# Macaron block with latent attention: weights folded from a casting DMA behind the first projection, output-side fold moved into the attention loop, value products of two full chunks together, softmax inverse split in two

### What is the reference?

```python
def ffn(x, weight, disha):                     # weight 1024x1024, disha 64x1024
    pooled = x.reshape(*x.shape[:-1], 1024 // 64, 64).sum(axis=-2)
    return x @ weight.T + pooled @ disha

def attn(x, ...):                              # 16 heads of 64, latent 32 per head
    q, k, v = heads(split(x @ c_attn_w.T + c_attn_b))
    q_lat, k_lat, v_lat = q @ q2l_w.T + q2l_b, k @ kv2l_w.T + kv2l_b, v @ kv2l_w.T + kv2l_b
    q_lat, k_lat = rope(q_lat), rope(k_lat)
    att = softmax(causal((q_lat @ wqk_w.T + wqk_b) @ k_lat.T / sqrt(32)))
    y = (att @ v_lat) @ l2o_w.T + l2o_b
    return y @ cproj_w.T + cproj_b

x = x + 0.5 * ffn(layernorm(x))
x = x + attn(layernorm(x))
x = x + 0.5 * ffn(layernorm(x))                # x: (32, 2048, 1024) float32
```

### What does the change do?

- Set-up: the 24 slabs of `w_attn` (and 8 of `cprojT`) are loaded by GpSimd's casting DMA straight to bf16, into tiles that are not in use yet, instead of as float32 by SyncE through `x_sb` and a cast on DVE or ACT each. The 12 folds of two slabs each stand behind the F1 units and the QK units of tile 0, each with one eviction on ACT (DVE and ACT shared them before).
- The fold of the output projection (CF, 8 units) and the constant row (CE, 2 units) leave the set-up. They become the "behind" work of step 1, evicted by DVE through banks 6 and 7.
- In the loop, for full chunks, the values' products of chunks c-1 and c (c odd) stand together behind the scores of chunk c+1; behind the scores between them none stand. The share of fill that each chunk gets is as before.
- The inverse of the row sums is split: the logarithm stays where both stood, the exponential (`rinv`) and the scaling of y stand one chunk later than each did.
- In the later tiles V 1 stands further ahead, between ap2 3 and T2 3.

```diff
@@ _ahead
     if n == 0:
         o += [("T2", 2), ("ap2", 3), ("T2", 3)]
         for m in range(8):
-            o += [("fold", m), ("QK", m)] + ([("R", m - 1)] if m > 0 else [])
+            o += [("QK", m)] + ([("fold", 8 + (m - 1) // 2)] if m % 2 else []) + ([("R", m - 1)] if m > 0 else [])
             o += [("NQ",)] if m == 5 else []
-        o += [("fold", 8), ("R", 7), ("fold", 9), ("NK",), ("fold", 10), ("MB",), ("fold", 11)]
-        o += [("V", j) for j in range(4)] + [("fold", f) for f in range(12, 16)] + [("ceff",)]
+        o += [("V", 0), ("R", 7), ("V", 1), ("NK",), ("V", 2), ("MB",), ("V", 3)]
+        for m, k in enumerate([k for k in o if k[0] == "F1"]):
+            o.insert(o.index(k) + 1, ("fold", m))
     else:
-        o += [("V", 0), ("T2", 2), ("ap2", 3), ("T2", 3)]
+        o += [("V", 0), ("T2", 2), ("ap2", 3), ("V", 1), ("T2", 3)]
...
+def _project():
+    return [("CF", 0, g, h) for g in range(4) for h in range(2)] + [("CE", 0, 0), ("CE", 0, 1)]
...
@@ _plan
     behind = [k for n in (_behind_of(s, nt, ns) if s >= 0 else []) for k in _behind(n)]
+    if s == (1 if nt >= 3 else 0):
+        behind = _project()
...
         if c == 0 and s > 0:
+            o.append(("rinv", s - 1, 3))
+        if c == (1 if nt >= 3 else 0) and s > 0:
             o.append(("ymul", s - 1, 3))
+        if c > 0 and ("PV", s, c - 1) not in o:
+            o.append(("PV", s, c - 1))
+            if c % n < 4 * t and c % n % 2 == 1:
+                o.append(("PV", s, c))
         if c > 0:
-            o.append(("PV", s, c - 1))
             if c % n == 0:
                 o.append(("end", s, c // n - 1))
             if c % n == 1 and c > n:
+                o.append(("rinv", s, c // n - 1))
+            if c % n == 2 and c > n:
                 o.append(("ymul", s, c // n - 1))
...
@@ sync_prog
         load_x(3)
-        for k in range(32):
-            slab(k)
...
         for i in range(4, min(NXA, NSUB)):
-            K.wait_ge(sy, "sync", caster(last[i])[1], ("cast", last[i]))
+            K.wait_ge(sy, "sync", "dve_done", ("me", i - 3))
             load_x(i)
...
@@ pool_prog
+        def load_slab(k):
+            src = d_wattn[128 * k:128 * k + 128, :] if k < 24 else d_cpT[128 * (k - 24):128 * (k - 24) + 128, :]
+            pool.dma_start(out=slab(k), in_=src).then_inc(
+                *K.up("w_in%d" % (k // 2) if k < 24 else "cp_in", ("slab", k // 2), 16))
+
+        K.wait_ge(pool, "pool", "me_in2", 0)
         load_xT(0)
+        K.wait_ge(pool, "pool", "me_in5", 0)
+        for k in range(24):
+            load_slab(k)
         for k in plan:
             if k[0] in ("st1", "st2", "st3"):
                 rstd(*k)
+            elif k == ("fold", 0, 8):
+                for i in range(24, 32):
+                    load_slab(i)
...
@@ pe_prog
         def fold(f):
+            bk = 2 + 2 * (f % 2)
+            K.wait_ge(pe, "pe", "w_in%d" % f, ("slab", f))
+            if f >= 2:
+                K.wait_ge(pe, "pe", "act_done", ("fold", f - 2))
+            else:
+                K.wait_ge(pe, "pe", "dve_done", "biases")
             for k in (2 * f, 2 * f + 1):
...
+                for c in range(8):
+                    mm = pe.matmul(PS[:, 512 * (bk + k % 2) + 64 * c:512 * (bk + k % 2) + 64 * c + 64],
+                                   slab(k)[:, 128 * c:128 * c + 128], bd_q if k < 8 else bd_kv, start=True, stop=True)
+            mm.then_inc(*K.up("pe_done", ("fold", f)))
+
+        def fold_cp(n, g, h):
+            bk = start_unit(("CF", n, g, h))
+            K.wait_ge(pe, "pe", "cp_in", ("slab", 15))
+            for o in range(2):
+                mm = pe.matmul(PS[64 * o:64 * o + 64, 512 * bk:512 * bk + 512], bd_l2o,
+                               slab(24 + 2 * g + o)[:, 512 * h:512 * h + 512], start=True, stop=True,
+                               tile_position=(0, 64 * o))
+            mm.then_inc(*K.up("pe_done", ("CF", n, g, h)))
+
+        def const_row(n, h):
+            bk = start_unit(("CE", n, h))
+            row = PS[0:1, 512 * bk:512 * bk + 512]
+            for k in range(8):
+                pe.matmul(row, l2ob8[:, k:k + 1], slab(24 + k)[:, 512 * h:512 * h + 512], start=(k == 0), stop=False)
             for g in range(4):
+                K.wait_ge(pe, "pe", "dve_done", ("ev", "CF", n, g, h))
+                mm = pe.matmul(row, bv4[:, g:g + 1], cp_w[:, 1024 * g + 512 * h:1024 * g + 512 * h + 512],
+                               start=False, stop=(g == 3))
+            mm.then_inc(*K.up("pe_done", ("CE", n, h)))
...
@@ act_prog
+        def logarithm(n, g):
+            K.wait_ge(act, "act", "pe_done", ("PV", n, (g + 1) * nchunk(n) - 1))
+            K.wait_ge(act, "act", "dve_done", ("y", n, g - 1) if g else ("y", n - 1, 3) if n else "smalls")
+            act.activation(r_sb[:], bank(5), AF.Ln).then_inc(*K.up("act_done", ("ln", n, g)))
+
         def inverse(n, g):
-            K.wait_ge(act, "act", "pe_done", ("PV", n, (g + 1) * nchunk(n) - 1))
-            K.wait_ge(act, "act", "dve_done", ("y", n, g - 1) if g else ("y", n - 1, 3))
-            act.activation(r_sb[:], bank(5), AF.Ln).then_inc(*K.up("act_done", ("ln", n, g)))
             K.wait_ge(act, "act", "act_done", ("ln", n, g))
             act.activation(r_sb[:], r_sb[:], AF.Exp, scale=-1.0).then_inc(*K.up("act_done", ("rinv", n, g)))
...
         def fold(f):
...
+            K.wait_ge(act, "act", "pe_done", ("fold", f))
+            act.activation(fold_dst(f), fold_src(f), AF.Copy).then_inc(*K.up("act_done", ("fold", f)))
```

More of the change, by code:

```diff
@@ L80 @@
          "cpb_in", "rope_in", "xt_in"]
-        + ["me_in%d" % i for i in range(8)]
+        + ["me_in%d" % i for i in range(8)] + ["w_in%d" % i for i in range(12)] + ["cp_in"]
         + ["xin%d" % i for i in range(NX)] + ["out%d" % i for i in range(NX)])
@@ L112, in _ahead @@
     elif n + 1 < ns:
-        for j, before in enumerate([("QK", n, 2), ("QK", n, 4), ("QK", n, 6), ("V", n, 1)]):
+        for j, before in enumerate([("QK", n, 2), ("QK", n, 4), ("QK", n, 6), ("V", n, 2)]):
             o.insert(o.index(before), ("st1", n + 1, j))
@@ L124, in _behind @@
     return [(k[0], n) + k[1:] for k in o]
-TENSOR = {"F1": 8, "QK": 8, "V": 8, "F2": 8, "CP": 5, "R": 3, "T2": 4, "T3": 4, "NQ": 1, "NK": 1}
+TENSOR = {"F1": 8, "QK": 8, "V": 8, "F2": 8, "CP": 5, "R": 3, "T2": 4, "T3": 4, "NQ": 1, "NK": 1, "CF": 3, "CE": 12}
 VECTOR = {"st1": 6, "st2": 6, "st3": 6, "ap2": 3, "ap3": 3, "F1": 3, "QK": 6, "V": 3, "CP": 3, "F2": 3,
-          "NQ": 3, "NK": 4, "MB": 2}
+          "NQ": 3, "NK": 4, "MB": 2, "CF": 3, "CE": 6}
 PARTS = {"F1": 4, "QK": 4, "V": 4, "F2": 4, "CP": 2}
+def _project():
+    return [("CF", 0, g, h) for g in range(4) for h in range(2)] + [("CE", 0, 0), ("CE", 0, 1)]
 def _split(o):
@@ L200, in _plan @@
     if s == ns:
-        return held + [("ymul", s - 1, 3)] + fill
+        return held + [("rinv", s - 1, 3), ("ymul", s - 1, 3)] + fill
     t = s % nt
@@ L331, in _lay_down, with slab @@
     PT4 = PT.ap().rearrange("p (b r t) -> p b r t", b=3, r=4)
-    disha = y_sb.bitcast(F32)
+    disha = lnT2.bitcast(F32)
     PS3 = PS.ap().rearrange("p (b w) -> p b w", b=8)
     PSB4 = PSB.ap().rearrange("p (b d w) -> p b d w", b=8, d=8)
-    wb = PT
+    cpb = lnT3.bitcast(F32)
+    def slab(k):
+        if k < 2:
+            return lnT3[:, 1024 * k:1024 * k + 1024]
+        if k < 6:
+            return PT[:, 1024 * (k - 2):1024 * (k - 2) + 1024]
+        if k < 12:
+            return y_sb[:, 1024 * (k - 6):1024 * (k - 6) + 1024]
+        if k < 14:
+            return q_sb[:, 2048 + 1024 * (k - 12):2048 + 1024 * (k - 12) + 1024]
+        if k < 16:
+            return sq_sb[:, 1024 * (k - 14):1024 * (k - 14) + 1024]
+        if k < 24:
+            kv, i = (k_sb, k - 16) if k < 20 else (v_sb, k - 20)
+            return kv[:, 2048 + 1024 * i:2048 + 1024 * i + 1024]
+        kv, i = (k_sb, k - 24) if k < 28 else (v_sb, k - 28)
+        return kv[:, 3 * 2048 + 1024 * i:3 * 2048 + 1024 * i + 1024]
     def bank(i, hi=512):
@@ L373, in emptied @@
         return "act_done" if k[0] == "R" else "dve_done", ("ev",) + k
-    UNITS = [k for k in plan if k[0] in ("F1", "T2", "CP", "T3", "QK", "R", "NQ", "NK", "MB", "V", "F2")]
+    UNITS = [k for k in plan if k[0] in ("F1", "T2", "CP", "T3", "QK", "R", "NQ", "NK", "MB", "V", "F2", "CF", "CE")]
     unit_no = {k: i for i, k in enumerate(UNITS)}
@@ L379, in dense @@
         return 6 + unit_no[k] % 2
[L381 to L391, removed]
     def sync_prog(sy):
@@ L430, in sync_prog @@
         load_x(3)
-        for k in range(32):
-            slab(k)
[L433 to L436, removed]
         for i in range(4, min(NXA, NSUB)):
-            K.wait_ge(sy, "sync", caster(last[i])[1], ("cast", last[i]))
+            K.wait_ge(sy, "sync", "dve_done", ("me", i - 3))
             load_x(i)
+        K.wait_ge(sy, "sync", "pe_done", ("fold", 0))
+        sy.dma_start(out=cpb[0:1, 0:1024], in_=d_cpb).then_inc(*K.up("cpb_in", 0, 16))
```

(101 more changed lines are left out.)

13 lines of the change are left out of this document (2 added, 11 removed).

### What did one profiled run look like?

The page is one execution under the profiler, slowest core; times in us unless marked ns, Lnnn a source line. Parts: engine busy times, 40 slices in busy tenths (PEclk is TensorE's granted clock), DMA queues, the critical chain, the costliest instruction groups (busy, mean ns, idle before and its releaser), DMA issues.

```text
span 2182.0 us, 36746 instructions; the slowest of 8 cores (2170.2 to 2182.0 us)
## 1 busy us (share of the span) xinstructions
PE 1785.3 (82%) x13578; PEld 621.0 (28%) x13578; DVE 1169.1 (54%) x2038; ACT 1315.3 (60%) x985; POOL 332.0 (15%) x582
## 2 busy tenths in 40 slices
PE   3666878888887888888887888888887878888777
PEld 0222222323233232323233233332323223222222
DVE  5446555645546565646456654645555655643334
ACT  1233576767764466766774556676775456676772
POOL 0111221211112121111111221121111211010000
PEclk9778999999999899999999999999999989998999
DMA  7447121214123132313214122312314031111211
GB/s 227 129 156 222 35 68 54 69 64 126 49 76 95 54 87 78 93 54 107 78 54 116 54 78 83 97 54 76 110 44 126 35 78 61 42 40 40 78 39 68
DMA packets 65025, 179.62 MB, mean 82 GB/s; under 512 B 5970, under 2 KB 26706, under 8 KB 64852
## 3 DMA queue, kind: packets, MB, share of 16 engines
q1 hardware_dynamic: 47956, 160.50, 21.2%
q0 software_dynamic: 16896, 16.78, 5.1%
HBM read 126.92 MB, written 67.11 MB: 89 GB/s over the span
## 4 chain that ended last, share of the span: by engine, by line
PE 55%; ACT 18%; DVE 13%; issue 10%; DMA 2%; POOL 1%; SPq 0%; DVEq 0%; ACTq 0%; POOLq 0%
ACT PT L1045 16%; PE PS L584 9%; PE PS L654 8%; PE PS L637 8%; PE PS L561 8%; PE PS L680 5%; PE PS L628 5%; PE PS L617 4%; PE PS L685 3%; DVE bn L821 3%; DVE w_sb L877 2%; DVE ln_sb L839 2%; PE PS L626 1%; PE PS L573 1%; DMA x_sb<-ffnT 1%
## 5 line engine op out<-in xcount | busy, mean ns | idle before, releaser
L1045 ACT ACTIVATE PT<-PS,bexp 128x2048 bf16<-128x2048 f32 (+3 forms) x640 | 1094.3, 1710 | 612.7 <-PE PS L654 591.1
L654 PE MATMUL PS<-q_sb,k_sb 32*128 32x512 bf16 (+3 forms) x2560 | 239.2, 361 | 152.2 <-ACT PT L1045 151.1
L584 PE MATMUL PS<-lnT,wqk_w 128*128 128x512 bf16 x1024 | 276.8, 407 | 54.4 <-DVE wqk_w L954 15.7
L561 PE MATMUL PS<-me_w,xT_sb 128*128 128x512 bf16 x1024 | 277.7, 406 | 39.4 <-DVE x_sb L848 29.6
L637 PE MATMUL PS<-me_w,lnT 128*128 128x512 bf16 x1024 | 259.4, 384 | 13.4 <-DVE w_sb L877 5.9
L680 PE MATMUL PS<-PT,v_sb 128*32 128x512 bf16 (+3 forms) x2560 | 240.8, 366 | 18.5 <-DVE PT L924 15.3
L821 DVE BATCH_NORM_STATS2 bn<-x_sb 128x6 f32<-128x512 f32 x384 | 244.7, 679 | 3.3 <-DMA x_sb<-x 0.9
L685 PE MATMUL PS<-PT,consts_sb 128*32 128x512 bf16 (+3 forms) x2560 | 234.9, 356 | 0.0
L877 DVE SCALAR_TENSOR_TENSOR u_sb<-PS,bqk,cos_sb 128x512 bf16<-128x512 f32 x128 | 95.8, 748 | 212.4 <-PE PS L584 212.4
L503 POOL TENSOR_SCALAR vv<-mv 128x1 f32<-128x1 f32 x192 | 41.0, 214 | 985.8 <-DVE mv L824 984.9
L654 PEld LDWEIGHTS PS<-q_sb,k_sb 32*128 32x128 bf16 x2560 | 71.8, 91 | 417.3 <-issue 414.4
(11 more groups left out here) (87 smaller groups left out, 1551.8 us busy)
## 6 DMA issues: line engine op xcount, KB each, us to landing
x_sb<-x SPq DMA_DIRECT2D x64, 512.0 KB, 5.1
x_d<-x_sb SPq DMA_DIRECT2D x64, 512.0 KB, 2.9
x_sb<-x_d SPq DMA_DIRECT2D x64, 512.0 KB, 3.5
out<-x_sb SPq DMA_DIRECT2D x64, 512.0 KB, 2.7
xT_sb<-xT POOLq DMA_DIRECT2D x32, 512.0 KB, 9.8
x_sb<-w_attn SPq DMA_DIRECT2D x24, 512.0 KB, 4.9
x_sb<-ffnT SPq DMA_DIRECT2D x8, 512.0 KB, 17.9
x_sb<-cprojT SPq DMA_DIRECT2D x8, 512.0 KB, 7.7
```

The source lines that it names most:

```text
L561: mm = pe.matmul(bank(bk), xT3[:, d, 128 * j:128 * j + 128], me_w[:, 1024 * d + 512 * h:1024 * d + 512 * h + 512], start=(d == 0), stop=(d ...
L584: mm = pe.matmul(bank(bk), wqk_w[:, 1024 * d + 128 * m:1024 * d + 128 * m + 128], lnT2_3[:, d, :], start=(d == 0), stop=(d == 7))
L654: mm = pe.matmul(PS[:, 512 * r + off:512 * r + 512], k_sb[32 * r:32 * r + 32, 2048 * kt + T * g + 128 * (c % 4): 2048 * kt + T * g + 128 * ...
L1045: act.activation(PT4[:, e % 3, :, off:], PS3[:, 0:4, off:], AF.Exp, bias=bexp[:, b:b + 1]).then_inc(*K.up("act_done", ("exp", n, i)))
```

### How fast was the old version?

| what | value |
|---|---|
| time, median of 3 runs | 2180.42 us (2180.06 to 2182.19) |
| profiled execution, its own time | 2183.53 us |
| span of its slowest core (all cores 2170.2 to 2182.0) | 2182.0 us |
| TensorE (PE) busy | 1785.3 us, 82% |
| ScalarE (ACT) busy | 1315.3 us, 60% |
| VectorE (DVE) busy | 1169.1 us, 54% |
| first scores (first start of L654) | 166.6 us |
| scores L654, values L680, row sums L685: PE busy | 239.2, 240.8, 234.9 us, x2560 each |
| scores waiting for an exponential (PE L654 on ACT L1045) | 151.1 us in 198 waits |
| logarithm L1051 and exponential L1053 of the row sums | median 588 ns and 629 ns, x64 each |
| issuing one half of `xT_sb` from GpSimd (L494) | median 802 ns |
| output projection L628 | 156.5 us busy in 512 matmuls |

### Did it help?

New time over old: 0.9843, so faster.

The new kernel takes 2146.74 us (median of 4 runs, 2146.08 to 2147.82) against 2181.22 us: ratio 0.9843, 95% interval [0.9826, 0.986]. That is 34.5 us less. (2181.22 us is the median of four executions of the kernel before; the 2180.42 us given ahead is that of three of them.) The forecast was 2139 us, range 2108 to 2168. In some executions the cores of one half of the chip show a lower granted clock and the time is some per cent longer; every median, ratio and comparison here leaves these out.

The account below looks back on a forecast made before the run. Set-up's chain of loads, casts, folds and evictions, and a loop where 2.75 us a chunk just covers the 2.62 us exponential: -46 - 8 + 6 + 20 - 13 = -41, hence 2139 us, range 2108 to 2168.

Parts of the forecast that it names:

- first scores: Set-up: with early bf16 slabs and eight folds in the gaps of F1, they start near 120 us, 46 us less.
- the stretch after: Stretch following the first scores: token loads no longer stand behind the slabs, which shortens it by about 8 us.
- the moved fold: Step 1: CF and CE bring some 40 matmuls, 12 us, of which 6 us are counted as added time.
- pairing: Loop: chunk without values waits 0.4 us; 0.3 us lost on up to 160 pairs, halved, counted as +20 us.
- the split inverse: Loop: hides most of 0.6 us behind scores in perhaps a third of 64 groups, -13 us.
- own matmuls: Set-up: the QK and V stretches need about 26 and 10 us for these.
- early folds: Set-up: eight folds laid in the gaps of F1, allowed 5 us for lengthening F1.
- The issues: Set-up: 24 on GpSimd at 0.8 us each take about 20 us and end near the first statistics.
- the halving: Loop: present waits of 151 us show fill is uneven, which halves the pairing loss, leaving +20 us.

### Why was the prediction right, and which of its terms were not?

The prediction added five terms: first scores 46 us earlier, 8 us saved in the stretch after them, 6 us for the moved fold, 20 us for pairing, 13 us gained by the split inverse; -41 us and 2139 us in all. Measured were -34.5 us and 2146.7 us. The sign and the main mechanism stand. Three terms were off in size (the stretch after, the moved fold, pairing) and two things were left out (the order of V, the loop's clock). That the sum still came within 8 us is in part luck: the misses go both ways, as shown below.

**The main cause.** The shorter set-up makes the gain. With the new set-up and moved fold alone, and the attention loop as before, the kernel took 2138.3 us against 2183.0 us for the kernel before on the same chip, -45 us. The split inverse takes off another 17 (2121.5 us). Pairing gives back 7 (2128.4 us), and the new order of V on top of it 18 (2146.7 us, on a chip on which the kernel before was 2 us faster). Of the 45 us, by the mean of the cores, the set-up gives 42 and step 0 gives 5, step 1 takes back 13.5, and 13 come from steps 2 to 15, whose plan had not changed. So the prediction's -48 us for the first three terms was met only with the help of 13 us that it did not have in its sum.

**Set-up, right in size.** The prediction said that the QK and V stretches need 26 and 10 us for their own matmuls, and that early folds would lengthen F1 by 5. The first scores start at 123.4 us and not at 166.6, 43 us earlier; QK took 28 us and V with its tail 12. "Own matmuls" is not what fills the QK stretch: a QK unit has 1.90 us of them in a pace of 3.5 us, and the rest is the wait for its two evictions on VectorE. The first QK unit did start later, at 83.6 us instead of 80.4. The reason in the trace is a load, not the matmuls of the folds: the chain of waits has 49.7 us for one slab that GpSimd issued at 29 us, with all DMA engines busy through this time (share 1.05, 216 GB/s). TensorE waited for slabs 16.4 us in all, in seven waits. The issues, about 0.6 us each against 0.8 assumed, were done at 34 us, before the first statistics at 42 us, as forecast. A part that the prediction did not name is the clock: in the QK stretch the granted clock was 0.71 before, between its levels of 1.2 and 2.4 GHz, with TensorE waiting for casts and evictions between units, and 0.91 now; the same eight QK units took 24.3 and 17.4 us. No run takes the casting loads, the early folds and the clock apart. The Trainium skill ("DMA: Bandwidth & Descriptors", section "SWDGE vs HWDGE vs iDMA") states that a cast during a DMA can only be issued from GpSimd; here all 32 casting loads come from GpSimd's queue, and no run tried another.

**The stretch after, too large.** The 8 us rested on token loads no longer behind the slabs. Step 0 became 2.6 us shorter in the new kernel, and 5 us with the loop as before. In the new kernel's chain the wait for the loads is gone, as forecast, but four statistics of 1.3 us and then TensorE's own units stand in its place.

**The moved fold, half its size.** The prediction put the fold's matmuls at 12 us and charged 6, without a reason for the other half. Step 1 grew from 89.3 to 101.3 us, all of the 12 us. With the fold put back at the end of the set-up the kernel took 2149.1 us, with step 1 at 89.1 us and the set-up 11 us longer. So this move was worth nothing within the measurement. On one core of each kernel TensorE was busy 73.4 us and idle 16.1 in step 1 before, busy 82.6 and idle 19.0 after: the added work went on top, and none of the idle time took it up.

**Pairing, right in mechanism, short in size.** The prediction said that the chunk without values has 2.2 us of work against 2.62 us from one exponential to the next, and that the other chunk cannot give the wait back: 0.3 us lost on each of 160 pairs, halved to 20 us since today's waits were uneven already. With each chunk's products by themselves again the kernel took 2116.5 us, so pairing cost 30. In the fourth tiles of a sequence the exponentials stand 2.66 and 3.07 us apart with pairing, 2.79 and 2.81 without; in the third tiles 2.78 and 3.31 against 2.84 and 2.95. By the lengths of the steps (mean of the cores) the 96 pairs of the fourth tiles cost 12.5 us and the 64 of the third 14.9: 27 us where the prediction had 20, so the halving was too much. Another 9 us lie in the second tiles, whose 32 pairs it left out. What pairing was to save it did save, the seam of about 0.1 us where TensorE goes from one kind of product to the other, 11 us of busy time over steps 2 to 15; but 39 us of idle came with it. With pairing kept and about 0.5 us of fill moved from the chunk with two pairs of products to the one with none, the kernel took 2125.4 us. That shows the uneven share of fill as the cause of 21 of the 30 us. The 9 that are left stand in the third tiles, and their cause stays open. The Trainium skill ("TensorEngine Tiling (Array Packing)", section "Key Properties") says that a change of tiling mode drains the engine; these starts agree in direction, 0.32 us at such a change against 0.22 us between products of the same mode.

**The split inverse, right.** Forecast 13 us, measured 12 to 17 in three pairs of kernels: about 2164 to 2146.7 us with pairing, 2129.0 to 2116.5 without, and 2138.3 to 2121.5 without pairing and in the old order of V. In the first line below, of the kernel before, VectorE waits 54.4 us for the exponential of the row sums; the second is the new kernel's:

```profile
  DVE y_sb L938: 54.4, 40
```

```profile
  DVE y_sb L942: 17.3, 16
```

At the turn from one head group to the next the logarithm (0.59 us) now stands alone in the 0.65 us in which ScalarE waits for scores anyway: in the fourth tiles the time from the group's first exponential to its second falls from 2.73 to 2.62 us, and from its second to its third from 3.09 to 2.81 (unpaired kernels, old order of V).

**Left out: the order of V.** The prediction did not price V 1's earlier place. With pairing it costs 18 us (2128.4 to 2146.7); over steps 2 to 15 TensorE is idle 12 us more, and its clock was 0.971 of full against 0.976, about 7 us on 1520 us of busy time by the same kind of estimate. Without pairing the idle time stays the same within 2 us (272 and 274). In both cases the new order ends 14 to 16 us of TensorE's waits for a layer norm's output on VectorE, and brings 25 to 28 us of waits for rotary products there and 9 for the tile `diag`; other waits shrink. The difference between the two cases lies in the scores' wait for exponentials: 3 us less with the new order where chunks stand alone, 7 us more where they are paired. Why it goes so is not settled.

**Left out: the loop's clock.** With the plan of steps 2 to 15 the same as before, and only the set-up new, these steps took 13 us less. TensorE's mean granted clock in them (four cores) was 0.966 of full against 0.961, which at 1556 us busy is about 8 us (an estimate from these numbers); busy time fell by 9 us and idle time by 3. That the clock alone can change the length shows among the cores of that one kernel: in a step of 64 chunks two of them had about 21.5 us of idle time each, and the one at a clock of 1.00 took 174.5 us, the one at 0.98 took 177.4. Why the clock rose, and the last 3 or 4 us, stay open. The same holds for every comparison above: pairing adds 30 us of idle time in the old order of V and 39 in the new one, and that its cost in the kernel's time is 7 and 30 us is in part due to clocks that happened to go 0.971 to 0.976 and 0.973 to 0.971.

### What carries over to other kernels?

When the fill between dependent chunks keeps its even share, moving work between chunks makes it uneven: give the chunk that lost work more fill, or one chunk waits out the exponential and the other pays in full. Idle time in a stage is not yet room for work from another: step 1 had 16 us of it, was given 12 us of work, and grew by 12 us. Two changes that are each small may not add: pairing cost 7 or 30 us by the order of another unit, so undo one at a time from the final kernel and also add one at a time to the first. And compare idle time and granted clock beside the times, or a difference in the clock of half a per cent passes for an effect of the order.

### What did the runs show of the hardware that was not expected?

- 24 casting loads of 512 KB each, issued within 13 us, landed over more than 50 us beside token traffic: median time to landing rose from 17.2 us for the first tile loaded to 61.3 us for the last, with the DMA engines fully busy at 223 GB/s. How fast these loads came through, not how fast they were issued, set when the folds could end.

```profile
lnT<-w_attn POOLq DMA_DIRECT2D x2, 256.0 KB, 17.2
PT<-w_attn POOLq DMA_DIRECT2D x4, 256.0 KB, 24.2
v_sb<-w_attn POOLq DMA_DIRECT2D x4, 256.0 KB, 61.3
```

  (Tile, queue and count, KB written to the tile by each, median us to landing; window of 20 to 85 us of the new kernel.)
- The granted clock in the same laid-out loop differed by 0.5% between two kernels that differ only ahead of it (0.961 and 0.966), and by up to 1.6% between the loops of all runs (0.961 to 0.976), which is as much as some of the effects looked for. It differs between cores of one execution too: in the loop of the kernel before, one core had 0.958 and took 1842 us, another 0.9625 and 1837 us, both with 282 to 284 us of idle time.
